# An attention and feed-forward kernel: paired normalisation jobs, and the order of an exponential and a copy where two passes meet

**Profile.** One profiled execution on the slowest core, in us unless ns is written; L12 is line 12 of the kernel. 1 busy time (PEld: TensorE's weight loads), 2 busy tenths in 40 slices (PEclk: granted clock), 3 DMA queues, 4 the chain that ended last, 5 costly groups with the idle time before them and its releaser, 6 DMA issues.

```text
span 912.9 us, 20242 instructions
## 1 busy us (share of the span) xinstructions
PE 747.4 (82%) x7366; PEld 471.8 (52%) x7366; DVE 734.8 (80%) x2236; ACT 527.5 (58%) x1059; POOL 244.2 (27%) x237
## 2 busy tenths in 40 slices
PE   0744588887888888786888878898889899999998
PEld 0531344443455444344554434553336688888887
DVE  8537788999989899995989999889983766666675
ACT  1451167877766788774688778688897212111111
POOL 6220044444434444542445444300000000000000
PEclk9975599999999999998999999999999999999999
DMA  6023200002340001324000023410002011111100
GB/s 197 23 76 97 83 2 25 24 25 72 94 128 14 25 25 38 79 80 125 14 21 29 25 73 92 114 28 2 3 14 70 13 47 47 47 47 47 47 24 24
DMA packets 53013, 47.05 MB, mean 52 GB/s; under 512 B 7494, under 2 KB 46249, under 8 KB 52908
## 3 DMA queue, kind: packets, MB, share of 16 engines
q1 hardware_dynamic: 51196, 43.57, 16.4%
q10 hardware_dynamic: 1712, 2.11, 0.7%
HBM read 28.61 MB, written 16.78 MB: 50 GB/s over the span
## 4 chain that ended last, share of the span: by engine, by line
DVE 42%; PE 39%; ACT 12%; issue 4%; ACTq 1%; DVEq 0%; POOL 0%; PEldq 0%; PEld 0%; POOLq 0%
DVE maxj L854 12%; DVE mfull L858 10%; PE sc L1258 8%; ACT probs L725 7%; PE ov L1337 6%; PE mx L1394 5%; PE mx L1132 5%; DVE picked L1051 4%; PE sc L1184 3%; PE mx L1157 3%; PE mx L1258 2%; PE sc L1179 2%; DVE parts L839 2%; DVE xnT L966 2%; PE mx L1307 1%
## 5 line engine op out<-in xcount | busy, mean ns | idle before, releaser
L725 ACT ACTIVATE probs<-sc,escale 128x512 f32<-128x512 f32 (+1 forms) x640 | 378.8, 648 | 77.6 <-PE sc L1184 63.4
L587 POOL TENSOR_TENSOR wlook<-wlook,picked 128x484 f32 (+1 forms) x144 | 177.6, 1240 | 265.8 <-DVE picked L1051 265.3
L854 DVE CUSTOM_DVE_ANT_0 maxj<-mx,causal 128x128 bf16<-128x128 f32 (+3 forms) x512 | 219.3, 487 | 21.8 <-PE mx L1157 21.3
L858 DVE TENSOR_REDUCE mfull<-mx 128x1 f32<-128x512 f32 x256 | 162.7, 684 | 37.6 <-PE mx L1157 37.2
L1337 PE MATMUL ov<-probs,vaug 128*32 128x256 f32 (+1 forms) x2560 | 159.9, 368 | 0.2 <-issue 0.2
L1157 PE MATMUL mx<-ks,qs 48*128 48x512 f16 (+3 forms) x768 | 117.2, 341 | 45.9 <-DVE mfull L858 23.6
L1184 PE MATMUL sc<-qs,ks 50*128 50x256 f16 (+1 forms) x1280 | 119.2, 265 | 26.4 <-ACT probs L725 25.5
L1337 PEld LDWEIGHTS ov<-probs,vaug 128*32 128x32 f32 x2560 | 67.1, 109 | 68.7 <-issue 40.8
L549 POOL TENSOR_TENSOR rstd<-var,minus_half 128x4 f32<-128x4 f32 (+1 forms) x12 | 16.4, 1365 | 300.8 <-DVE var L796 300.8
L679 ACT ACTIVATE probs<-sc 128x512 f32<-128x512 f32 x40 | 23.9, 598 | 120.6 <-PE sc L1258 86.4
L1184 PEld LDWEIGHTS sc<-qs,ks 50*128 50x128 f16 x1280 | 47.5, 95 | 83.1 <-ACT probs L725 63.5
(11 more groups left out here) (144 smaller groups left out, 1332.5 us busy)
## 6 DMA issues: line engine op xcount, KB each, us to landing
parts_scratch<-parts SPq DMA_DIRECT2D x16, 512.0 KB, 3.2
qs<-parts_scratch SPq DMA_DIRECT2D x96, 64.0 KB, 2.2
ks<-parts_scratch SPq DMA_DIRECT2D x96, 64.0 KB, 2.2
xin<-in_L_attn_x_dram SPq DMA_DIRECT2D x4, 1024.0 KB, 6.9
xres<-in_L_attn_x_dram SPq DMA_DIRECT2D x32, 128.0 KB, 2.2
x_scratch<-x2t SPq DMA_DIRECT2D x32, 128.0 KB, 1.7
xin<-x_scratch SPq DMA_DIRECT2D x8, 512.0 KB, 4.0
out_dram<-x2t SPq DMA_DIRECT2D x32, 128.0 KB, 1.8
```

The lines of the kernel that those rows point to most:

```text
L587: nc.gpsimd.tensor_tensor(w, w, picked[:, step % 2, 0:LW], ALU.add).then_inc(picked_free, 1)
L725: nc.scalar.activation(probs[:, u % NPROBS, par * HP:(par + 1) * HP, 0:w], sc_bank(u, par)[:, :, 0:w], ACT.Exp, scale=escale[:, 0:1]).then ...
L854: last = nc.vector.tensor_tensor_reduce(out=maxj[:, k, col:col + w], in0=src, in1=causal[:, BANK - w:], scale=1.0, scalar=LEAST, op0=ALU.a ...
L858: last = nc.vector.reduce_max(mfull[:, at], src, AX_X)
```

**Starting point.**

- median of 3 runs: 920.65 us (919.9 to 923.13)
- profiled execution: 914.66 us, span 912.9 us
- PE busy: 747.4 us (82%)
- DVE busy: 734.8 us (80%)
- ACT busy: 527.5 us (58%)
- POOL busy: 244.2 us (27%)
- chain that ended last: DVE 42%, PE 39%, ACT 12%, issue 4%

**Task.**

```python
# x: (4, 1024, 256), 16 heads of 16, 688 hidden units
def layer(x):
    x = x + attn(layernorm(x))
    return x + ffn(layernorm(x))

def attn(x):
    q, k, v = split(x @ w_qkv + b_qkv, 3)
    q = rmsnorm(q, q_ln_w); k = rmsnorm(k, k_ln_w)      # over all 256 columns
    ...                                                # to (B, 16 heads, S, 16)
    scores = einsum('bhqd,bhkd->bhqk', q, k) / sqrt(16)
    probs = softmax(where(causal, scores, min))
    return einsum('bhqk,bhkd->bhqd', probs, v) @ w_out + b_out

def ffn(x):                                            # weights are lut[idx], 16 values
    h = silu(x @ lut[gate_idx].T) * (x @ lut[up_idx].T)
    return h @ lut[down_idx].T
```

**Patch.** In groups 0 to 2 of a pass two chunks of queries share one job ("CC"): four transposes into one bank, one reciprocal of 128x16 and one multiplication of 128x256, placed where the second chunk's job stood. The last group keeps its jobs of one chunk. `oT` grows from two buffers to four. At the end of a pass that has a successor, the copy of the last chunk's `ov` moves from ScalarE's end of the pass to behind the first exponential unit of the next pass; `av_done` keeps a lead of four over the seam for that.

```diff
         for g in range(NG):
             for l, qc in CHUNK_END.items():
                 p = NPER * g + l // 2 + 2
-                if p < NP:
+                if g == NG - 1 and p < NP:
                     jobs[p].append(("C", g, qc))
+                elif g < NG - 1 and qc % 2 == 1:
+                    jobs[p].append(("CC", g, qc))
...
-        oT = sb("oT", [P, 2, QC])
-        rden = sb("rden", [P, 2, 2, GH])
+        oT = sb("oT", [P, NQC, QC])
+        rden = sb("rden", [P, 2, 4, GH])
...
+                lead = NPROBS if carry else 0
+
                 def out_chunk(u):
 
-                    act.wait_ge(av_done, u + 1)
-                    c = u // NU * NQC + CHUNK_END[u % NU]
-                    nc.scalar.copy(oT[:, c % 2, :], ov[:, 0:QC]).then_inc(oT_ready, 1)
+                    act.wait_ge(av_done, lead + u + 1)
+                    nc.scalar.copy(oT[:, CHUNK_END[u % NU], :], ov[:, 0:QC]).then_inc(oT_ready, 1)
...
                 for u in range(NG * NU):
                     l = u % NU
-                    if u >= NPROBS:
-                        act.wait_ge(av_done, u - NPROBS + 1)
-                    n(av_done)
+                    if lead + u >= NPROBS:
+                        act.wait_ge(av_done, lead + u - NPROBS + 1)
+                        n(av_done)
                     act.wait_ge(sc_ready, n(sc_ready))
...
-                    elif u and (l - 1) % NU in CHUNK_END:
+                    elif (u or carry) and (l - 1) % NU in CHUNK_END:
                         out_chunk(u - 1)
-                out_chunk(NG * NU - 1)
+                if not nxt:
+                    out_chunk(NG * NU - 1)
...
-                    elif kind == "C":
+                    elif kind in ("C", "CC"):
                         g, qc = job[1:3]
+                        t1 = 2 * qc + 2
+                        t0 = t1 - (4 if kind == "CC" else 2)
                         dve.wait_ge(misc_dve, n(misc_dve))
                         k, m = banks.of(*job)
-                        o = m[:, 0:2 * P].rearrange("p (t h c) -> p t h c", t=2, h=GH)
-                        nc.vector.reciprocal(rden[:, qc % 2, :, :], o[:, :, :, HD])
+                        o = m[:, 0:(t1 - t0) * P].rearrange("p (t h c) -> p t h c", t=t1 - t0, h=GH)
+                        den = rden[:, qc // 2 if kind == "CC" else qc % 2, 0:t1 - t0, :]
+                        nc.vector.reciprocal(den, o[:, :, :, HD])
                         own()
                         nc.vector.tensor_tensor(
-                            attn[:, 2 * qc:2 * qc + 2, g * GH * HD:(g + 1) * GH * HD].rearrange("p t (h c) -> p t h c", h=GH),
-                            o[:, :, :, 0:HD], rden[:, qc % 2, :, :].unsqueeze(3).broadcast_to([P, 2, GH, HD]),
+                            attn[:, t0:t1, g * GH * HD:(g + 1) * GH * HD].rearrange("p t (h c) -> p t h c", h=GH),
+                            o[:, :, :, 0:HD], den.unsqueeze(3).broadcast_to([P, t1 - t0, GH, HD]),
                             ALU.mult).then_inc(bank_free[k], 1)
...
-                                                       oT[:, (g * NQC + qc) % 2, i * P:(i + 1) * P], ident[:, :])
+                                                       oT[:, qc, i * P:(i + 1) * P], ident[:, :])
+                        last.then_inc(misc_dve, 1)
+                    elif kind == "CC":
+                        qc = job[2]
+                        m = take(*job)
+                        for i in range(4):
+                            last = nc.tensor.transpose(m[:, i * P:(i + 1) * P], oT[:, qc - 1 + i // 2, i % 2 * P:(i % 2 + 1) * P],
+                                                       ident[:, :])
                         last.then_inc(misc_dve, 1)
```

**Outcome.** The edit saved 1.3% of the run time.

The changed kernel took 904.22 us (median of 4 runs, 903.74 to 910.63) against 920.27 us before (median of 4). The ratio is 0.9869, with a 95% interval of 0.9826 to 0.9912: 1.3% faster, where 0.9% was forecast; the median lies 2.8 us under the forecast range.

What follows compares the result with a forecast made beforehand. VectorE was taken to set the pace for most of the attention passes. Pairing's 5.5 us and the seams' 3.5 us sum to 9 us, less 1 us for bank turns: likeliest 912.5 us, range 907 to 918.

Steps and rivals of the forecast that it cites:

- Faster, through the paired normalisation: Paired jobs in groups 0 to 2 of four passes: 0.41 us of VectorE saved per pair, about 5.5 us of time.
- where DVE is the limit this is time: In the attention passes, VectorE's 9.8 us of saved work shortens the kernel for 55 to 60% of it, about 5.5 us.
- The seam gives 3.5 us: Between passes, the first exponential ahead of the copy lets TensorE restart earlier: 1.2 us per seam, three seams, together 3.5 us.
- Fewer turns may cost up to 1 us a seam, 16 us at worst: Bank turns cost up to 1 us a seam; at worst 0.1 us in each of 160 periods, 16 us; slower: 0.06.

**Why the prediction was right in its direction and too small.**

**The main cause.** The gain comes from the pairing, and it hangs on the bank turn of `mx` that each even chunk's job no longer takes: with that turn put back, what VectorE saves is worth nothing. With the pairing alone the kernel took 905.05 us against 917.43 for the kernel before, run beside it (ratio 0.9877). With the same merged instructions, but an empty job where each even chunk's had stood, which only took a bank, transposed 128x128 into it and gave it back, it took 920.7 us against 917.73: nothing of the gain was left. That holds at like clock too (918.5 against 918.1 us at a granted clock of 0.955, by the estimate from a fit to all executions). Most of the gain lies in eight stretches, from ScalarE's copy for the third chunk of queries to that for the fourth, in groups 0 and 1 of each pass: 8.77 of the 11.65 us by which the last copy came earlier. They were 8.70 us shorter when the even chunk's job was only moved, with all of its instructions, and 0.01 us shorter with the empty job back. In that stretch of group 1 in pass 0 the traces show how. Before the change TensorE's projection waited 1.0 us for VectorE to empty bank 3, and VectorE then idled 1.31 us for its next fill; after it the projection found its bank free, VectorE idled 0.43 us, and the stretch fell from 17.66 to 16.19 us. With the empty job back it was 17.64 us, and the work that VectorE no longer had there had turned into idle time. The empty job also has a transpose and a hand-over to VectorE, which were not tried apart from the turn.

**"Faster, through the paired normalisation": right, for the wrong reason.** The forecast took 0.41 us of VectorE's work for each of 24 pairs, 9.8 us, weighted it with 55 to 60% and came to 5.5 us. The work was somewhat oversized: the multiplication fell as forecast, from 2 x 292 to 425 ns, but the reciprocal of 128x16 takes 252 ns and not 202, so a pair saves 0.31 us beside the nop, and VectorE's busy time fell by 6.4 us in all. The step that failed is "where DVE is the limit this is time": a high busy share was read as a limit of VectorE's own. In the stretch of 17.66 us VectorE was busy 15.27 us, and what set the pace was the wait that passed from VectorE's reduction through a bank to TensorE and back. That 1.06 us of idle time went, beside 0.41 us of work, had no term in the sum. So the pairing gave 12.4 us by the medians where 5.5 were forecast.

**The parts of the pairing, taken one by one.** Two separate jobs at the odd chunk's place took 917.85 us against 917.43, so no gain: the stretches without the even chunk's job were 1.04 and 1.44 us shorter in pass 2, but the first to the second chunk of group 1, with two turns together, took 1.29 us longer, and the second to the third of group 2 took 2.05 us longer at a granted clock of 0.85. Putting both into one bank, with VectorE's instructions still split, gave 911.77 us, 0.62% less than before: the second turn was gone, and those two stretches were 0.46 us shorter and 0.16 us longer than before the change. Merging the instructions as well gave 905.05 us. Those last 6.7 us by the medians (5.6 by the ratios) are not all VectorE's work either: in the trace with split instructions TensorE's clock was at half for some 7 us in two of the passes, and the stretch around it was 2.5 us longer than with merged ones, twice; in pass 2 merging gave 0.2 to 0.3 us in two of the stretches of groups 1 and 2 where the clock stood and nothing in the others, and 0.2 us was lost again in group 3. By the fit of time to granted clock, merging is worth 3.6 us at like clock. With one reciprocal and two multiplications the kernel took 907.05 us. The ten executions with split instructions had clocks of 0.944 to 0.953, the four with merged ones 0.951 to 0.958; whether the instructions bring the lower clock is open, as each kernel has only one trace, and so the 3.6 us is an estimate and no separation. The Trainium skill (TensorE: Matmul & The Clock Gate, "Part 1: The HAM clock gate") says that the throttled state is the default and activity releases it. The traces here show the two levels, 0.50 and 1.00 (1.2 and 2.4 GHz), but not what made the difference: with split instructions TensorE was busy 4.95 of 7 us up to a fall in pass 2, and 4.94 of 7 us up to the same point of pass 0, where the clock stayed.

**"The seam gives 3.5 us": wrong, it gives nothing.** With the reordered exponential alone the kernel took 921.33 us, ratio 1.0009 (0.9967 to 1.0052); at like clock it lies at 917.9 us, against 918.0 before. The forecast took the releaser that the profile named, ScalarE's exponential, for the only thing that held TensorE, and guessed that TensorE would go on near 265. The exponential did start 1.9 us earlier, but TensorE began the next pass 2.38 us after its last matmul of the pass before, as it had; at the loop's turn the pause went from 7.10 to 7.30 us and at the third seam it stayed at 2.64. So the wait for the exponential does not set TensorE's pause between two passes. What it does there is to drain, take its semaphores down and start the next code; what in it takes the time was not tried.

**"Fewer turns may cost up to 1 us a seam, 16 us at worst": wrong in sign.** The shift by six turns a pass cost nothing in TensorE's pause at the seams: over the first, the lead of the kernel with the pairing alone stayed at 4.10 us, and that of the changed kernel went from 3.02 to 3.06. Inside the passes fewer turns were the source of the gain. The forecast looked at which bank meets which at the seam, and not at the rows in which a matmul waited for VectorE to empty a bank, though these were in the waits of the kernel before: 12.4 us of `mx` fills behind `mfull` and 3.4 us of projections between 200 and 560 us.

**Luck in the number.** The forecast of 912.5 us missed 904.22 by 8.3 us only because its errors partly cancelled: the seam's 3.5 us were nothing, and the pairing gave more than twice its term.

**What to carry to other kernels.**

When several kinds of work share a ring of banks in a fixed order, count a job by its turn as well as by its instructions: a short job can put a long matmul behind a bank that has only just been filled. Look for waits of the producer on its consumer's last read, and write the turns of that period down; an engine 86% busy can still be waiting in such a circle. And before an instruction is moved ahead of a wait, look at what the engine behind it does in the meantime: the releaser in the profile is only the last of those that held it.

**What the runs showed of the hardware that was not expected.**

In all eight traces TensorE paused for 2.34 to 2.38 us at the first seam and 2.57 to 2.64 us at the third, with ScalarE's exponential early or late, and for 6.95 to 7.70 us at the second, the turn of the hardware loop. At full clock some stretches repeat to 0.02 us: the third to the fourth chunk of group 1 was shorter by 1.47, 1.48 and 1.47 us in three passes. Not all do: the same stretch of group 2 took 12.89 us in pass 0 of the changed kernel and 12.08 in passes 1 and 2. The clock moves a whole kernel: the kernel before took 912.8 us at a granted clock of 0.964 and 925.33 us at 0.945, and a stretch with some 7 us at half clock was 2.5 us longer. Across the first seam (from the pass's last copy of `ov` to the next one) the clock was 1.00 in the traces of before, of the seam alone and of the changed kernel (5.66 to 5.87 us), and 0.76 in the other five, all with the jobs paired or moved and the old order at the seam (7.00 to 7.12 us). Whether the exponential's place keeps the clock up there is open, with one trace for each; it did not at the third seam, where the seam alone had 0.76.
